# Layer 0 of a two-layer attention and expert kernel on eight cores: two look accumulators by turns in the opening, split output products, GpSimd's sums in another order

## The chip, the cores and the metric

The kernel runs as one program on the 8 cores of one Trainium2 chip. Two batch rows of 1024 tokens are computed; four cores share a row. The cores don't wait for each other in the stage that is changed, and each computes layer 0's attention for its whole row. The metric is the device time of the slowest core, in microseconds (us), as the median of several runs.

## What is computed

```python
x = x + L0_attn(layernorm(x))     # 16 heads of 64, keys and queries through a 64-wide latent, softmax, output product
x = x + L0_ffn(layernorm(x))      # 8 experts, the best 2 of each token
x = x + L1_attn(layernorm(x))     # causal, with rotary parts
x = x + L1_ffn(layernorm(x))      # shared expert and 8 experts, the best 2
...
q = z @ wq @ fcq_w + fcq_b
k = z @ wk @ fck_w + fck_b
v = z @ wv @ fcv_w + fcv_b
scores = jnp.einsum('bihd,bjhd->bhij', q, k) / scale
attn = jax.nn.softmax(scores, axis=-1)
out = jnp.einsum('bhij,bjhd->bihd', attn, v)
return out.reshape(b, n, N_HEAD * D_V) @ fco_w + fco_b
```

Only layer 0's attention and the preparation of its router's logits are touched. The softmax is computed with a shift near each row's maximum, and its sums are taken over all 1024 keys.

## The kernel before, in words

`l0_attention` works in 16 steps g = 0 to 15, each for one pair of heads and one block of 512 queries; two steps in a row (n = g // 2, j = g % 2) form a unit of bookkeeping. A step has eight key tiles kt of 128 keys. The order of all the work is one list, made by `opening()` and `group_of(g, i)` (four groups i = 0 to 3 a step, two tiles each), and every engine walks the same list and does its own part of each item:

- `q`: project the queries of a step into the PSUM bank `work` (TensorE, L846), leading part `q_lead` on ScalarE (L582), rest `q_rest` on VectorE (L694).
- `s`, a look: two matmuls of leading parts only into the PSUM buffer `look` (L859), and a maximum over it on VectorE (`largest`, L700). Eight looks make the row maxima of a step. The looks run ahead of the scores by 12: 12 stand in the opening, and each group of step g holds two that belong to the steps behind.
- `M`, `m`: the maximum of the halves (L705), turned by a small matmul (L949), and `mrow` (L715), which a DMA carries into `q_row`.
- `S`: the scores of one tile into `lane0` or `lane1` (L882; the first two tiles of a step also L891 with `q_row`), and the exponential into `prob[kt]` on ScalarE (L614).
- `V`: the product with the values, into `pv` (L902), two tiles behind; `ut` keeps it at a step's end (L595).
- `a`: VectorE adds `prob[0]` and `prob[1]` into `psum_k` (`first_sum`, L728); GpSimd then adds tiles 2 to 7 one by one (L572). `psum_k` lies in SBUF in spite of its name. Six adds a step, 15 steps; the last step's are done otherwise (`add_last`, L740).
- `l`, `r`, `n`, `g`: the row sums over the partitions, their inverse, `on` = `ut` times the spread inverse (L802, VectorE, both inputs in SBUF), and the output product. `n` stands in the first group of an odd step from g = 3 on.
- `H`, `G`, `B`: products of weights in the opening. `H` (L928) and `B` (L940) write `lane0`, `G` (L934) writes `lane1`.
- `R`, `X`, `P`: the first half of the tokens is normalised ahead of time for layer 0's router and experts. `X` turns it into `work` (L977) and VectorE copies it to `xt` (L820); ScalarE's leading part of `early_x` (L641) comes beside tile 4 of step 13, VectorE's rest (L824) in `P` at the end of step 13.
- Pieces of the expert weights are split beside the tiles 3 and 5 of steps 1, 3 and 5 (`rest_of_piece`, L747, VectorE, all in SBUF).

Where an engine stands in the list is fixed, so an instruction that waits holds back everything behind it on its engine. The semaphores `look_filled` and `look_read` pace the looks, `summed` and `first_summed` the sums.

```python
pool.wait_ge(exp_done, unit_of(g, kt) + 1)
if kt == 2:
    pool.wait_ge(first_summed, g + 1)
else:
    pool.wait_ge(summed, per * g + kt - 2)
nc.gpsimd.tensor_tensor(total, total, prob[kt][:, :, :], ALU.add).then_inc(summed, 1)
```

Of the kernel before, what the change touches and what calls it, by code (L numbers as in the profile page):

```python
# [344 lines left out]
TURN_AT, ROOT_AT, NORMAL_AT, LEAD_AT, EXP_AT = 2, 12, 4, 12, 3  # L345
# [5 lines left out]
LOOKS_AHEAD = 4  # L351


def opening():

    looks = [("s", 0, x) for x in range(LOOKS0)] + [("s", 1, x) for x in range(LOOKS_AHEAD)]
    return ([("q", 0, 0), ("H", 0, 0), looks[0], ("q", 1, 0), looks[1], ("G", 0, 0)] + looks[2:4] + [("B", 0, 0)]
            + looks[4:8] + [("M", 0, 0), looks[8], ("m", 0, 0)] + looks[9:])


def group_of(g, i):

    n, j = divmod(g, 2)
    looks = [divmod(LOOKS0 * (g + 1) + LOOKS_AHEAD + 2 * i + a, LOOKS0) for a in range(2)]
# [5 lines left out]
    if i == 1 and g + 1 < STEPS:  # L370
        out.append(("M", g + 1, 0))
# [31 lines left out]
def l0_attention(nc, m, d):  # L403
    with ExitStack() as ctx:
# [17 lines left out]
        k_step = on  # L422
        ones = sb("ones", [P, 32])
# [117 lines left out]
        def _(pool):  # L541
# [19 lines left out]
            per = NT - 2  # L561
# [12 lines left out]
        @block.scalar  # L574
        def _(act):
# [27 lines left out]
            def exponential(g, kt):  # L603
# [43 lines left out]
            for kind, g, x in order:  # L647
# [5 lines left out]
                elif kind == "H":  # L653
                    for b in range(NBLK):

                        act.wait_ge(shift_filled, b + 1)
                        nc.scalar.activation(m.shift[:, ts(b, BLK)], lane[0][0:H0, b, :], ACT.Identity, bias=m.shift_c[:, 0:1]
# [4 lines left out]
                elif kind == "G":  # L662

                    act.wait_ge(value_filled, 1)
                    nc.scalar.copy(m.g_all[:, :, :].rearrange("p g e -> p (g e)"), lane[1][:, :, :].rearrange("p a n -> p (a n)"))
                    nc.scalar.copy(m.g_last[:, :, :].rearrange("p g e -> p (g e)"), lane[1][:, 1, 2 * E:4 * E]
                                   ).then_inc(value_read, 1)
                elif kind == "B":

                    act.wait_ge(bias_filled, 1)  # L670
                    nc.scalar.activation(m.out_bias[:, :], lane[0][:, 0, 0:1], ACT.Identity, bias=m.bo[:, 0:1]
                                         ).then_inc(value_read, 1)
                    load_exp_table(nc, m)
# [8 lines left out]
        def _(v):  # L682
# [14 lines left out]
            def largest(g, x):  # L697

                v.wait_ge(look_filled, LOOKS0 * g + x + 1)
                nc.vector.reduce_max(mx[g % 2][:, x % 2, :, x // 2], look[:, :, :], AX.X).then_inc(look_read, 1)  # L700
# [57 lines left out]
            def beside(n, at):  # L758
# [20 lines left out]
            for kind, g, x in order:  # L779
# [37 lines left out]
                elif kind == "X":  # L817

                    v.wait_ge(work_filled, work_at[(kind, g, x)] + 1)
                    nc.vector.tensor_copy(xt, work[:, :]).then_inc(work_read, 1)  # L820
                elif kind == "P":

                    v.wait_ge(early_act, LEAD)
                    nc.vector.tensor_tensor(m.early_x[:, 1, :], xt, m.early_x[:, 0, :].bitcast(F32), ALU.subtract  # L824
                                            ).then_inc(early_dve, 1)
# [10 lines left out]
        def _(pe):  # L836
# [13 lines left out]
            def look_at(g, x):  # L850
                if g or x:

                    pe.wait_ge(look_read, LOOKS0 * g + x)
# [3 lines left out]
                for h in R2:  # L857
                    rows = slice(D0 * h, D0 * (h + 1))
                    ins = nc.tensor.matmul(look[:, h, :], q_lead[g % 3][rows, ts(x // 2, P)], m.k_lead[rows, ts(x % 2, BLK)],  # L859
# [3 lines left out]
            def scores(g, kt):  # L863
# [59 lines left out]
            for kind, g, x in order:  # L923
                if kind == "q":
                    query(g)
                elif kind == "H":
                    for b in range(NBLK):
                        nc.tensor.matmul(lane[0][:, b, :], m.shift_w[:, :], m.aq[:, ts(b, BLK)], start=True, stop=True  # L928
                                         ).then_inc(shift_filled, 1)
                elif kind == "G":  # L930

                    pe.wait_ge(m.late_in, 16 * 4)
                    for p in range(PAIRS):
                        ins = nc.tensor.matmul(lane[1][:, p // 4, ts(p % 4, E)], m.fv[:, p, :], m.fo[:, p, :], start=True, stop=True)  # L934
                    ins.then_inc(value_filled, 1)
                elif kind == "B":

                    pe.wait_ge(shift_read, NBLK)
                    for p in range(PAIRS):
                        ins = nc.tensor.matmul(lane[0][:, 0, 0:1], m.fo[:, p, :], m.bv[:, p:p + 1], start=(p == 0),  # L940
# [1474 lines left out]
```

## Time and profile before

| | us |
|---|---|
| median of 3 runs (lowest, highest) | 577.94 (576.31, 610.95) |
| the profiled execution | 576.11 |
| its span on the slowest core (core 0) | 574.4 |
| spans of all cores | 564.0 to 574.4 |
| TensorE / VectorE / ScalarE / GpSimd busy on core 0 | 510.4 / 345.4 / 266.1 / 266.1 |
| layer 0's attention (core 0) | about 22.9 to 373 |

The profiled execution's time is 1.7 us more than its span. Times in the text are us from the start of core 0's span. An instruction's line number is that of the kernel before. "x2" behind a group is the number of instructions merged into it; for TensorE the two matmuls of a pair (one for each head, on half of the array's rows) run side by side.

### The profile page before, as it was taken

How to read it: one execution, taken by the hardware profiler on the slowest of the kernel's cores; microseconds unless marked ns; L12 is line 12 of the kernel's file. 1: busy time of each engine (PE TensorE's matmuls, PEld its weight loads, DVE VectorE, ACT ScalarE, POOL GpSimd, SP SyncE). 2: the span in 40 equal slices, each digit the busy share in tenths (PEclk: the TensorE clock that was granted, in tenths of full speed). 3: DMA queues.
4: the chain of work that ended last, by engine and by line, in shares of the span. 5: the costliest groups of instructions: out<-in, count | busy, mean ns of one | idle time of the engine just before them, and what ended most of it. 6: DMA issues, size and time to landing. Idle time of an engine off the chain costs nothing. (4 is left out here: it accounts for less than half of the span.)

```text
span 574.4 us, 7614 instructions; the slowest of 8 cores (564.0 to 574.4 us)
## 1 busy us (share of the span) xinstructions
PE 510.4 (89%) x2872; PEld 283.9 (49%) x2872; DVE 345.4 (60%) x566; ACT 266.1 (46%) x373; POOL 266.1 (46%) x162
## 2 busy tenths in 40 slices
PE   3865999999999999999999898977888777999998
PEld 2643444444444444444444433355664455555697
DVE  3645787686777766767577757246663676560321
ACT  2521454444534454454554434446453733345743
POOL 0400677967697669667776845032551201123000
PEclk9865999999999999999999988989997977799999
DMA  7201001100100101001001001042001959220000
GB/s 201 82 2 37 2 1 38 39 15 25 38 1 3 37 2 39 1 2 39 0 2 39 1 3 37 1 143 93 1 1 40 249 66 214 40 49 1 1 1 10
DMA packets 13192, 22.93 MB, mean 40 GB/s; under 512 B 5091, under 2 KB 8228, under 8 KB 13028
## 3 DMA queue, kind: packets, MB, share of 16 engines
q1 hardware_dynamic: 13156, 22.44, 15.6%
q8 instruction: 23, 0.38, 0.3%
q14 instruction: 13, 0.11, 0.1%
HBM read 17.44 MB, written 0.26 MB: 31 GB/s over the span
## 5 line engine op out<-in xcount | busy, mean ns | idle before, releaser
L572 POOL TENSOR_TENSOR psum_k<-psum_k,prob 128x1024 f32<-128x1024 f32 x90 | 215.7, 2396 | 107.9 <-DVE psum_k L728 76.9
L700 DVE TENSOR_REDUCE mx<-look 128x2 f32<-128x1024 f32 x128 | 156.6, 1224 | 90.2 <-PE look L859 90.1
L614 ACT ACTIVATE prob<-lane 128x1024 f32<-128x1024 f32 x128 | 124.7, 1022 | 159.3 <-PE lane L882 103.3
L902 PE MATMUL pv<-prob,c_all 128*64 128x512 f32 x512 | 125.3, 611 | 0.0
L859 PE MATMUL look<-k_lead,q_lead 64*128 64x512 f32 x256 | 66.0, 511 | 18.0 <-DVE mx L700 17.7
L859 PEld LDWEIGHTS look<-k_lead,q_lead 64*128 64x128 f32 x256 | 25.1, 193 | 87.5 <-DVE mx L700 61.9
L902 PEld LDWEIGHTS pv<-prob,c_all 128*64 128x64 f32 x512 | 31.4, 137 | 63.1 <-issue 50.4
L882 PE MATMUL lane<-q_lead,step_lead 64*128 64x512 f32 x256 | 51.9, 398 | 0.6 <-ACT prob L614 0.6
L882 PE MATMUL lane<-q_lead,step_rest 64*128 64x512 f32 x256 | 51.4, 393 | 0.0
L882 PE MATMUL lane<-q_rest,step_lead 64*128 64x512 f32 x256 | 51.4, 391 | 0.0
L1863 POOL TENSOR_SCALAR_AFFINE_SELECT prob<-prob 128x176 f32<-128x176 f32 (+2 forms) x32 | 13.9, 434 | 64.8 <-ACT prob L1829 64.8
L1341 POOL TENSOR_TENSOR hid_rest<-hid,hid_lead 128x512 fp32r<-128x512 f32 x16 | 20.6, 1288 | 32.9 <-ACT hid_lead L1281 32.9
L1829 ACT ACTIVATE prob<-ring 128x512 f32<-128x512 f32 (+5 forms) x28 | 18.5, 662 | 29.0 <-PE ring L1704 29.0
L882 PEld LDWEIGHTS lane<-q_lead,step_lead 64*128 64x128 f32 x256 | 24.7, 187 | 8.5 <-ACT prob L614 3.5
L1929 DVE CUSTOM_DVE_ANT_0 ring<-ring,hidden 128x1024 f32<-128x1024 f32 x16 | 19.6, 1236 | 13.8 <-PE ring L1689 13.6
L882 PEld LDWEIGHTS lane<-q_rest,step_lead 64*128 64x128 f32 x256 | 24.9, 187 | 5.0
L882 PEld LDWEIGHTS lane<-q_lead,step_rest 64*128 64x128 f32 x256 | 24.7, 186 | 4.9
L1704 PEld LDWEIGHTS ring<-qq,kk 128*128 128x128 f32 x128 | 19.5, 211 | 9.5 <-DVE mx L1929 3.8
L1704 PE MATMUL ring<-qq,kk 128*128 128x256 f32 (+5 forms) x128 | 23.1, 307 | 1.2 <-DMA qq<-mrow 1.1
L1689 PE MATMUL ring<-kk,qq 128*128 128x512 f32 x32 | 14.9, 568 | 7.7 <-DMA qq<-q_head 4.5
L2116 ACT ACTIVATE silu_t<-hidden_t,b 128x256 f32<-128x256 f32 x36 | 15.0, 473 | 11.6 <-PE hidden_t L2033 11.4
L595 ACT COPY ut<-pv 128x512 f32<-128x512 f32 x16 | 9.4, 588 | 21.7 <-PE pv L902 21.7
(309 smaller groups left out, 706.1 us busy)
## 6 DMA issues: line engine op xcount, KB each, us to landing
w_all<-in_experts SPq DMA_DIRECT2D x9, 512.0 KB, 6.1
rb<-scratch_sums SPq DMA_DIRECT2D x16, 256.0 KB
kk<-k_head SPq DMA_DIRECT2D x4, 512.0 KB, 6.6
whole<-in_experts SPq DMA_DIRECT2D x3, 512.0 KB, 3.7
kk<-kr SPq DMA_DIRECT2D x1, 1536.0 KB, 9.7
cs<-in_cs SPq DMA_DIRECT2D x1, 1024.0 KB, 7.3
hidden<-in_hidden SPq DMA_DIRECT2D x1, 768.0 KB, 8.9
fkb<-in_fkb SPq DMA_DIRECT2D x1, 520.0 KB, 8.8
```

Source lines behind the costliest of these rows:

```text
L572: nc.gpsimd.tensor_tensor(total, total, prob[kt][:, :, :], ALU.add).then_inc(summed, 1)
L614: nc.scalar.activation(prob[kt][:, :, :], lane[kt % 2][:, :, :], ACT.Exp, scale=D0 ** -0.5).then_inc(exp_done, 1)
L700: nc.vector.reduce_max(mx[g % 2][:, x % 2, :, x // 2], look[:, :, :], AX.X).then_inc(look_read, 1)
L859: ins = nc.tensor.matmul(look[:, h, :], q_lead[g % 3][rows, ts(x // 2, P)], m.k_lead[rows, ts(x % 2, BLK)], start=True, stop=True)
L882: ins = nc.tensor.matmul(buf[:, h, :], k[rows, keys], q[rows, :], start=(kt < 2 and i == 0), stop=(kt >= 2 and i == 2), skip_group_check=True)
L902: ins = nc.tensor.matmul(pv[D0 * h:D0 * (h + 1), :], m.c_all[:, kt, :], prob[kt][:, h, :], start=(kt == 0), stop=(kt == NT - 1))
L1341: nc.gpsimd.tensor_tensor(rest[n % R][:, :], hid[n % R][:, :], lead[n % R][:, :], ALU.subtract).then_inc(rest_done, 1)
L1689: ins = nc.tensor.matmul(buf[:, j, :], qq[k % SLOTS][:, x, P:2 * P], kk[k % SLOTS][:, x, ts(j, BLK)], start=True, stop=True)
L1704: ins = nc.tensor.matmul(by_head(item)[:, g, lo:MINE], kk[k % SLOTS][:, g, ts(kt, P)], qq[k % SLOTS][:, g, lo:MINE], start=True, stop=True)
L1829: nc.scalar.activation(prob[at % NP][:, :, lo:MINE], by_head(item)[:, :, lo:MINE], ACT.Exp, scale=SCALE1, **bias).then_inc(exp_done, 1)
L1929: ins = nc.vector.tensor_tensor_reduce(buf, buf, hid, 1.0, -3e38, ALU.add, ALU.max, mx[k % 2][:, x, 1:2])
L2116: ins = nc.scalar.activation(s[u % KEPT][:, i, :], hidden[u % UP][:, i, :], ACT.Silu, bias=m.b1[:, c:c + 1])
```

## The change

1. `lane0` serves as a second look buffer for every other of the first ten looks (`look_of`). `H` moves to `lane1` and `B` to `pv`, so that `lane0` is free. The opening has 10 looks instead of 12; the first two groups of step 0 hold three looks each instead of two.
2. The products `G` are split into two halves, each with its own copy on ScalarE; the exponential's table is loaded behind the second. `B` moves to the end of the opening.
3. VectorE's sum of tiles 0 and 1 goes to a buffer of its own, `first_two`. GpSimd starts with tiles 2 plus 3, adds 4 and 5, then `first_two`, then 6 and 7: still six adds.
4. `early_x`: ScalarE's copy moves from tile 4 of step 13 to tile 7 of step 12, VectorE's rest from the end of step 13 to its first tile; both read `work` instead of `xt`.

```diff
-TURN_AT, ROOT_AT, NORMAL_AT, LEAD_AT, EXP_AT = 2, 12, 4, 12, 3
+TURN_AT, ROOT_AT, NORMAL_AT, LEAD_AT, EXP_AT = 2, 12, 4, 7, 3
...
+LOOKS_OPENING = LOOKS0 + 2
+SUMS = 6
+SUM_OF = {2: 1, 3: 1, 4: 2, 5: 3, 6: 5, 7: 6}
+FIRST_SUM_OF = 4
...
-    looks = [("s", 0, x) for x in range(LOOKS0)] + [("s", 1, x) for x in range(LOOKS_AHEAD)]
-    return ([("q", 0, 0), ("H", 0, 0), looks[0], ("q", 1, 0), looks[1], ("G", 0, 0)] + looks[2:4] + [("B", 0, 0)]
-            + looks[4:8] + [("M", 0, 0), looks[8], ("m", 0, 0)] + looks[9:])
+    looks = [("s",) + divmod(x, LOOKS0) for x in range(LOOKS_OPENING)]
+    return ([("q", 0, 0), ("H", 0, 0)] + looks[0:3] + [("q", 1, 0), looks[3], ("G", 0, 0), looks[4], ("G", 1, 0)]
+            + looks[5:8] + [("M", 0, 0), ("m", 0, 0), looks[8], ("B", 0, 0), looks[9]])
...
-    looks = [divmod(LOOKS0 * (g + 1) + LOOKS_AHEAD + 2 * i + a, LOOKS0) for a in range(2)]
+    if g == 0 and i < 2:
+        looks = [divmod(LOOKS_OPENING + 3 * i + a, LOOKS0) for a in range(3)]
+    else:
+        looks = [divmod(LOOKS0 * (g + 1) + LOOKS_AHEAD + 2 * i + a, LOOKS0) for a in range(2)]
...
+        def look_of(g, x):
+            at = LOOKS0 * g + x
+            return lane[0] if at < LOOKS_OPENING and at % 2 else look
...
-                for kt in range(2, NT):
-
-                    pool.wait_ge(exp_done, unit_of(g, kt) + 1)
-                    if kt == 2:
+
+                pool.wait_ge(exp_done, unit_of(g, 3) + 1)
...
+                nc.gpsimd.tensor_tensor(total, prob[2][:, :, :], prob[3][:, :, :], ALU.add).then_inc(summed, 1)
+                for at in range(2, SUMS + 1):
+                    if at == FIRST_SUM_OF:
+
                         pool.wait_ge(first_summed, g + 1)
+                        part = first_two
                     else:
-                        pool.wait_ge(summed, per * g + kt - 2)
-                    nc.gpsimd.tensor_tensor(total, total, prob[kt][:, :, :], ALU.add).then_inc(summed, 1)
+                        kt = next(kt for kt in SUM_OF if SUM_OF[kt] == at)
+
+                        pool.wait_ge(exp_done, unit_of(g, kt) + 1)
+                        part = prob[kt]
+                    pool.wait_ge(summed, SUMS * g + at - 1)
+                    nc.gpsimd.tensor_tensor(total, total, part[:, :, :], ALU.add).then_inc(summed, 1)
...
-                    act.wait_ge(work_read, work_at[("X", 0, 0)] + 1)
-                    nc.scalar.copy(m.early_x[:, 0, :], xt).then_inc(early_act, 1)
+                    act.wait_ge(early_dve, REST)
+                    nc.scalar.copy(m.early_x[:, 0, :], work[:, :]).then_inc(early_act, 1)
...
-                nc.vector.tensor_tensor(psum_k[n % 2][:, j, :, :], prob[0][:, :, :], prob[1][:, :, :], ALU.add
+                nc.vector.tensor_tensor(first_two[:, :, :], prob[0][:, :, :], prob[1][:, :, :], ALU.add
                                         ).then_inc(first_summed, 1)
...
+                if n == AT_LOGITS and at == NT:
+
+                    v.wait_ge(early_act, LEAD)
+                    nc.vector.tensor_tensor(m.early_x[:, 1, :], work[:, :], m.early_x[:, 0, :].bitcast(F32), ALU.subtract
+                                            ).then_inc(work_read, 1)
...
-                if g or x:
-
-                    pe.wait_ge(look_read, LOOKS0 * g + x)
+                at = LOOKS0 * g + x
+                if at >= LOOKS_OPENING:
+
+                    pe.wait_ge(look_read, at)
+                elif at >= 2:
+
+                    pe.wait_ge(look_read, at - 1)
```

TensorE's order in the opening of `l0_attention`, before (behind a name stands its buffer's number: `lane0`, `lane1` are the two score buffers, `top_q0` the row maxima of step 0):

```order
L928 MATMUL lane0<-aq,shift_w 128x512 x2
L859 MATMUL look<-k_lead,q_lead0 128x512 x2
L846 MATMUL work<-aq,w_all 128x512 x2
L859 MATMUL look<-k_lead,q_lead0 128x512 x2
L934 MATMUL lane1<-prob6,prob7 128x128 x8
L859 MATMUL look<-k_lead,q_lead0 128x512 x4
L940 MATMUL lane0<-bv,prob6 128x1 x8
L859 MATMUL look<-k_lead,q_lead0 128x512 x8
L859 MATMUL look<-k_lead,q_lead1 128x512 x2
L949 MATMUL work<-ident,top_q0 8x128
L859 MATMUL look<-k_lead,q_lead1 128x512 x8
L882 MATMUL lane0<-q_lead0,step_lead 128x512 x2
```

TensorE's order in the same place now, from the second look to the one before the scores:

```order
L888 MATMUL lane0<-k_lead,q_lead0 128x512 x2
L888 MATMUL look<-k_lead,q_lead0 128x512 x2
L871 MATMUL work<-aq,w_all 128x512 x2
L888 MATMUL lane0<-k_lead,q_lead0 128x512 x2
L965 MATMUL lane1<-prob6,prob7 128x128 x4
L888 MATMUL look<-k_lead,q_lead0 128x512 x2
L965 MATMUL lane1<-prob6,prob7 128x128 x4
...
L978 MATMUL work<-ident,top_q0 8x128
L888 MATMUL look<-k_lead,q_lead1 128x512 x2
L969 MATMUL pv<-bv,prob6 128x1 x8
L888 MATMUL lane0<-k_lead,q_lead1 128x512 x2
L888 MATMUL look<-k_lead,q_lead1 128x512 x2
```

The query projection of step 1 has moved behind the third look, the products are in halves, the bias products stand behind look 8, and the scores follow the eleventh look instead of the thirteenth.

GpSimd's order in one step of the attention (the first), before:

```order
L572 TENSOR_TENSOR psum_k0<-psum_k0,prob2 128x1024
L572 TENSOR_TENSOR psum_k0<-psum_k0,prob3 128x1024
L572 TENSOR_TENSOR psum_k0<-psum_k0,prob4 128x1024
L572 TENSOR_TENSOR psum_k0<-psum_k0,prob5 128x1024
L572 TENSOR_TENSOR psum_k0<-psum_k0,prob6 128x1024
L572 TENSOR_TENSOR psum_k0<-psum_k0,prob7 128x1024
```

and now:

```order
L586 TENSOR_TENSOR psum_k0<-prob2,prob3 128x1024
L598 TENSOR_TENSOR psum_k0<-psum_k0,prob4 128x1024
L598 TENSOR_TENSOR psum_k0<-psum_k0,prob5 128x1024
L598 TENSOR_TENSOR psum_k0<-psum_k0,first_two 128x1024
L598 TENSOR_TENSOR psum_k0<-psum_k0,prob6 128x1024
L598 TENSOR_TENSOR psum_k0<-psum_k0,prob7 128x1024
```

The two tiles that came one after the other are one add; the vector sum, which was the first add's input, comes fourth; tile 4 is needed by the second add instead of the third.

## Rows read from the trace of the kernel before

**Rows 1.** Busy us of each engine by stretch, granted TensorE clock, DMA share, GB/s

```profile
40.00:50.00 10.00, 4.44 (x12) 1.48 (x12) 6.02 (x7) 0.00 (x0) 0.00 (x0) 0.50 0.18 51
...
200.00:220.00 20.00, 20.00 (x126) 9.48 (x122) 13.74 (x14) 9.61 (x11) 14.67 (x7) 1.00 0.01 2
...
330.00:340.00 10.00, 9.32 (x44) 3.29 (x46) 6.11 (x7) 2.64 (x4) 2.35 (x1) 0.83 0.01 2
```

**Rows 2.** Timeline of the opening: start, us, engine, line, operation, idle before

```profile
24.37 0.80 PE L859 MATMUL look<-k_lead,q_lead 64*128 64x512 f32 x2
25.21 1.23 DVE L700 TENSOR_REDUCE mx<-look 128x2 f32<-128x1024 f32 x1
27.21 3.62 PE L934 MATMUL lane<-prob 128*128 128x128 f32 x16
33.02 2.76 PE L940 MATMUL lane<-bv,prob 128*128 128x1 f32 x16
42.06 0.80 PE L859 MATMUL look<-k_lead,q_lead 64*128 64x512 f32 x2 [1.32 <-DVE mx L700]
44.90 0.59 PE L949 MATMUL work<-ident,top_q 128*8 128x128 f32 x2
52.64 0.80 PE L859 MATMUL look<-k_lead,q_lead 64*128 64x512 f32 x2 [1.32 <-DVE mx L700]
```

**Rows 3.** Timeline of step 0, first to third group

```profile
58.59 0.50 PE L859 MATMUL look<-k_lead,q_lead 64*128 64x512 f32 x2 [0.38 <-DVE mx L700]
58.98 0.75 DVE L694 SCALAR_TENSOR_TENSOR q_rest<-work,q_bias,q_lead 128x512 fp32r<-128x512 f32 x1 [0.44 <-ACT q_lead L582]
63.22 0.50 PE L859 MATMUL look<-k_lead,q_lead 64*128 64x512 f32 x2
```

**Rows 4.** Timeline of step 6 (to 192.45) and the start of step 7

```profile
175.69 1.94 ACT L614 ACTIVATE prob<-lane 128x1024 f32<-128x1024 f32 x2 [0.54 <-PE lane L882]
177.48 14.97 POOL L572 TENSOR_TENSOR psum_k<-psum_k,prob 128x1024 f32<-128x1024 f32 x6 [3.73 <-DVE psum_k L728]
180.80 1.94 ACT L614 ACTIVATE prob<-lane 128x1024 f32<-128x1024 f32 x2 [3.17 <-PE lane L882]
192.80 1.22 DVE L802 TENSOR_TENSOR on<-ut,rb 128x1024 f32<-128x1024 f32 x1
194.39 1.94 ACT L614 ACTIVATE prob<-lane 128x1024 f32<-128x1024 f32 x2 [0.54 <-PE lane L882]
195.06 1.21 DVE L728 TENSOR_TENSOR psum_k<-prob 128x1024 f32<-128x1024 f32 x1
195.20 0.50 PE L859 MATMUL look<-k_lead,q_lead 64*128 64x512 f32 x2 [0.16 <-DVE mx L700]
199.41 0.50 PE L859 MATMUL look<-k_lead,q_lead 64*128 64x512 f32 x2
```

**Rows 5.** Timeline: VectorE operations with two SBUF inputs, GpSimd beside them

```profile
78.47 0.68 DVE L747 TENSOR_TENSOR w_rest<-whole,w_lead 128x512 fp32r<-128x512 f32 x1
83.16 2.70 DVE L747 TENSOR_TENSOR w_rest<-whole,w_lead 128x512 fp32r<-128x512 f32 x1
87.05 0.51 PE L859 MATMUL look<-k_lead,q_lead 64*128 64x512 f32 x2 [1.07 <-DVE mx L700]
347.71 5.95 POOL L572 TENSOR_TENSOR psum_k<-psum_k,prob 128x1024 f32<-128x1024 f32 x2
351.35 3.39 DVE L802 TENSOR_TENSOR on<-ut,rb 128x1024 f32<-128x1024 f32 x1
```

**Rows 6.** Timeline of the end of step 13 and the start of step 14

```profile
324.54 1.94 PE L902 MATMUL pv<-prob,c_all 128*64 128x512 f32 x8
324.80 2.35 DVE L824 TENSOR_TENSOR early_x<-whole,early_x 128x512 fp32r<-128x512 f32 x1
330.68 0.62 PE L859 MATMUL look<-k_lead,q_lead 64*128 64x512 f32 x2 [1.94 <-DVE mx L700]
331.22 3.46 PE L902 MATMUL pv<-prob,c_all 128*64 128x512 f32 x8
```

More of the change, by code:

```diff
@@ L369, in group_of @@
     out += looks[1:2]
-    if i == 1 and g + 1 < STEPS:
+    if i == 1 and 0 < g < STEPS - 1:
         out.append(("M", g + 1, 0))
@@ L390, in group_of @@
             out.append(("V",) + divmod(NT * g + u, NT))
+        if u % 2 == 0:
+            out += looks[2:3]
+    if i == 1 and g == 0:
+        out.append(("M", 1, 0))
     return out
@@ L422, in l0_attention @@
         k_step = on
+        first_two = sb("first_two", [P, 2, BLK])
         ones = sb("ones", [P, 32])
@@ L656, in _ @@
                         act.wait_ge(shift_filled, b + 1)
-                        nc.scalar.activation(m.shift[:, ts(b, BLK)], lane[0][0:H0, b, :], ACT.Identity, bias=m.shift_c[:, 0:1]
+                        nc.scalar.activation(m.shift[:, ts(b, BLK)], lane[1][0:H0, b, :], ACT.Identity, bias=m.shift_c[:, 0:1]
                                              ).then_inc(shift_read, 1)
@@ L699, in largest @@
                 v.wait_ge(look_filled, LOOKS0 * g + x + 1)
-                nc.vector.reduce_max(mx[g % 2][:, x % 2, :, x // 2], look[:, :, :], AX.X).then_inc(look_read, 1)
+                nc.vector.reduce_max(mx[g % 2][:, x % 2, :, x // 2], look_of(g, x)[:, :, :], AX.X).then_inc(look_read, 1)
             def largest_of_halves(g):
@@ L819, in _ @@
                     v.wait_ge(work_filled, work_at[(kind, g, x)] + 1)
-                    nc.vector.tensor_copy(xt, work[:, :]).then_inc(work_read, 1)
+                    nc.vector.tensor_copy(xt, work[:, :]).then_inc(early_dve, 1)
                 elif kind == "P":
-                    v.wait_ge(early_act, LEAD)
-                    nc.vector.tensor_tensor(m.early_x[:, 1, :], xt, m.early_x[:, 0, :].bitcast(F32), ALU.subtract
-                                            ).then_inc(early_dve, 1)
                     v.wait_ge(work_filled, work_at[(kind, g, x)] + 1)
@@ L858, in look_at @@
                     rows = slice(D0 * h, D0 * (h + 1))
-                    ins = nc.tensor.matmul(look[:, h, :], q_lead[g % 3][rows, ts(x // 2, P)], m.k_lead[rows, ts(x % 2, BLK)],
+                    ins = nc.tensor.matmul(look_of(g, x)[:, h, :], q_lead[g % 3][rows, ts(x // 2, P)], m.k_lead[rows, ts(x % 2, BLK)],
                                            start=True, stop=True)
@@ L927, in _ @@
                     for b in range(NBLK):
-                        nc.tensor.matmul(lane[0][:, b, :], m.shift_w[:, :], m.aq[:, ts(b, BLK)], start=True, stop=True
+                        nc.tensor.matmul(lane[1][:, b, :], m.shift_w[:, :], m.aq[:, ts(b, BLK)], start=True, stop=True
                                          ).then_inc(shift_filled, 1)
@@ L932, in _ @@
                     pe.wait_ge(m.late_in, 16 * 4)
-                    for p in range(PAIRS):
+                    pe.wait_ge(shift_read, NBLK)
+                    for p in range(4 * g, 4 * g + 4):
                         ins = nc.tensor.matmul(lane[1][:, p // 4, ts(p % 4, E)], m.fv[:, p, :], m.fo[:, p, :], start=True, stop=True)
@@ L936, in _ @@
                 elif kind == "B":
-                    pe.wait_ge(shift_read, NBLK)
                     for p in range(PAIRS):
-                        ins = nc.tensor.matmul(lane[0][:, 0, 0:1], m.fo[:, p, :], m.bv[:, p:p + 1], start=(p == 0),
+                        ins = nc.tensor.matmul(pv[:, 0:1], m.fo[:, p, :], m.bv[:, p:p + 1], start=(p == 0),
                                                stop=(p == PAIRS - 1))
```

34 lines of the change are left out of this document (18 added, 16 removed).

## The prediction

> **What bounds the kernel now.** I read the busy shares by stretch first, then the timeline of the opening, then the waits of each engine, and last one even step and the odd step behind it instruction by instruction. The stretches [rows 1] tell three states of the attention stage. From 40 to 50 us TensorE is busy 4.44 of 10 us at a granted clock of 0.50, and VectorE 6.02: nobody is busy, they take turns. From 200 to 220 us TensorE is busy all 20 us while VectorE has 13.7 and GpSimd 14.7: the stage is bound by TensorE, and neither of the others costs anything while it stays out of TensorE's way. From 330 to 340 us it has a stall and a slow stretch again.
>
> The opening [rows 2] shows the turns. A look is two matmuls into the one buffer `look` (0.80 us), then a maximum over it on VectorE (1.23 us); the next look waits until that is read, so looks start 2.12 us apart (42.06, and so on to 52.64). Twelve of them stand ahead of the first scores, which follow the thirteenth at 52.64 us.
>
> **Opening (two accumulators, split products, two looks fewer).** Looks 0 to 9 alternate between `look` and `lane0`, so a matmul no longer waits for the maximum just before it, and VectorE sets the pace. I walk the new order with these durations from look 0 at 24.37 us, whose maximum ends at 26.44. Maxima of looks 1 and 2 end at 27.6 and 28.7 (1.14 us apart when none waits). The second query projection has moved behind look 2, so its rest is at 29.0 to 29.7 and look 3's maximum ends at 30.8. The 16 output-product instructions took 3.62 us in one piece; now one half runs from 28.9 to 30.7, look 4 to 31.5, the other half to 33.3 and look 5 to 34.1, read at 35.4. Look 7 shares `lane0` with it, so it runs from 35.4 to 36.2 and is read, behind look 6, at 37.7. The small matmul of the row maximum (0.59 us at 44.90 before) ends by 38.5 and VectorE's use of it by 38.8. Look 8, the bias products (2.76 us, all of it on TensorE here) and look 9 (0.8) bring TensorE to 42.8, look 9's maximum ends at 44.0, and look 10 with the first scores stands at 44.05 us instead of 52.64: 8.6 us earlier. That is with the 1.2 GHz clock throughout. Before, the clock was at 2.4 GHz between about 30 and 34 us; if it comes as early and stays, products and bias take half and the scores start at 41.75, 10.9 us earlier. I take 9.5. The first row maximum's DMA is issued by 39.9 us, at least 2 us ahead of the row matmuls that need it, as it was far ahead before.
>
> **Step 0 pays part back.** Two looks have moved into step 0 (three in each of its first two groups), back in the single buffer. Looks 12 and 13 now stand back to back, and the rest of query 2 (0.75 us) sits between the maxima of 11 and 12 on VectorE; look 13 waits 1.9 us where look 12 before waited 0.38 [rows 3]. In the second group the sum of the first two tiles (1.21 us in [rows 4]) stands between maxima too, and looks 15 and 16 wait 0.8 and 0.4 us. Summed, the look that opens the third group comes 14.25 us after step 0's start where it came 10.6 us after (52.64 to 63.22). That is 3.65 us with the old clock history, 1.3 us if the scores start at 2.4 GHz, 5 if the stalls keep it slow. I take 3.4.
>
> **GpSimd's sums.** Count and size stay: six adds of 128x1024 a step. But the order changes what is ready. Before, the sum on VectorE, tile 2 and tile 3 let GpSimd run two adds before tile 4 is needed. Now tiles 2 and 3 make one add, the next needs tile 4, and the vector sum comes only fourth. In step 6 [rows 4] the adds ran from 177.48 for 14.97 us, to 192.45. Now the first runs from 177.7 to 180.1, then GpSimd waits: the exponential of tile 4 is the first of the pair that starts at 180.80 and ends at 181.82. Five adds at 2.5 us (14.97/6) from 181.9 end at 194.4. So GpSimd ends each even step about 1 to 2 us later than before.
>
> What stands there? In each odd step from 3 to 13 VectorE multiplies `ut` by `rb` (`on`), two SBUF inputs, at 192.80 here: 0.35 us behind GpSimd's old end. The trace shows what such an operation does when GpSimd is busy [rows 5]: the subtraction of 512 columns takes 0.68 us at 78.47 and 2.70 us at 83.16, and `on` in the last step, started at 351.35 while GpSimd added until 353.66, ended at 354.74 (3.39 instead of 1.22 us), 1.08 us behind GpSimd's end. So `on` of step 7 would end at 194.4 + 1.08 = 195.5 instead of 194.0, 1.45 us late. The same subtraction in the six odd steps 3 to 13 gives 0.83, 0.94, 1.45, 1.45, 0.86 and 0.86 us: 6.4 us. Behind `on` on VectorE stands the maximum for which TensorE's next look already waits (0.16 us at 195.20, [rows 4]), so all of it lands on TensorE. Bounds: 0 (the adds end as before) and 6.4.
>
> The Trainium skill, SBUF — State Buffer, section "SBUF: two separate sides", says that VectorE operations with two SBUF inputs and GpSimd operations that read SBUF exclude each other for a whole instruction; by that rule the 3.39 us is a wait for the end of one add, which this trace bears out, and the change is charged the 6.4 us. If they only shared bandwidth, each `on` would be stretched rather than held back, and the term would be nearer 3 us than 6.
>
> There is a second meeting: after a late maximum the sum of the first two tiles wants to start at about 196.4, just when the exponential of tile 3 (194.39 + 1.94) releases GpSimd. If GpSimd wins, its add runs to 198.8, the sum to 199.9 and the next maximum to 201.1, and TensorE's look, due at 200.9 (199.41 before, plus 1.45), waits 0.2 us; in steps 3 and 5, where a weight subtraction stands there too, up to 1 us. 0 to 2.5 us over six steps; I take 1.0. A gain of the new gap: in step 1 the subtraction at 83.16 falls into GpSimd's wait for tile 4 and takes 0.68, so TensorE's stall of 1.07 us at 87.05 goes: -1.1. In the last step the meeting of `on` and GpSimd was there before and remains, by which add is running: -0.6 to +1.65, taken as +0.5.
>
> **Early layer-1 input (X, P).** The rest of `early_x` moves from step 13's end to its first group and is taken from `work` (PSUM) instead of SBUF. Before, it took 2.35 us at 324.80 beside GpSimd, and TensorE stalled 1.94 us at 330.68; on this core the clock then fell, and eight products took 3.46 us instead of 1.94 [rows 6]. With it gone the next maximum ends 0.6 us ahead of need. Gain 1.9 (cores whose clock stayed) to 3.5 us (this core); I take 3.0. The bank `work` is held longer, but next wanted by a query projection that comes after the new subtraction. ScalarE's copy moves with it, into a pause.
>
> **Sum.** -9.5 + 3.4 + 6.4 + 1.0 - 1.1 + 0.5 - 3.0 = -2.3 us. Six new stalls of about a microsecond may cost TensorE's clock once or so on the slowest of eight cores (1.5 us each time, the excess of the 3.46 us above): +1.2. From the profiled execution, 576.11 us (span 574.4 and 1.7 around it): 575.0 us. That execution is 1.8 us under the shown median of 577.94, so the forecast is 0.2 to 0.5% below before: no change that can be told (a measurement of this kernel tells about 2%).
>
> **Rivals.**
> 1. *The sums don't meet `on`* (GpSimd's second add isn't late, or VectorE gets through): 575.0 - 6.4 - 1.0 - 1.2 = 566.4. For it: the gap of 1.7 us depends on one exponential. Against: the trace has the two 0.35 to 0.85 us apart and the new chain is 1 to 2 us longer. Chance 0.22.
> 2. *Slower: the stalls bring the clock down.* Place: the look behind `on` in steps 3, 5, 7, 9, 11, 13. Price: the stretch at 1.2 GHz seen behind the 1.94 us stall, 1.5 us each. Six make 9 us against the 1.2 in my sum: 582.8. It ends slower than before from two of the six on. For: four cores of eight lost the clock behind that stall. Against: the others kept it, behind the 1.07 us stall at 87 us core 0 kept it, and these are no longer than 1.6. Chance 0.12.
> 3. *The opening gives only half*: look 10 at 44.05 and step 0 cold (+5), with the meetings: 575.0 + 0.9 + 1.6 = 577.5. Chance 0.13.
> My forecast, 571 to 579: 0.53.
>
> **Numbers.** Range 566 to 583: from rival 1 to rival 2. Faster by over 2% (under 566.4) needs rival 1 and a warm opening: 0.09. Slower by over 2%: 0.03. Within: 0.88.
>
> **What would show it.** Right: looks 0 to 9 spaced by 1.2 to 1.9 us; first scores at 42 to 45 us; a wait of about 2 us at the fourteenth look; GpSimd's six adds of an even step split 1 + 5 with 1.7 us between; `on` at 2 to 2.7 us in six odd steps with a look stalled behind each; no stall behind the P products. Wrong: `on` at 1.22 us in steps 3 to 13 (rival 1), a granted clock under 0.95 between 120 and 300 us (rival 2), or first scores after 46 us.

## The result, and the profile after

| | before | after |
|---|---|---|
| median, us (20 runs each) | 578.01 | 581.03 |
| ratio after / before, 95% interval | | 1.0053 (1.0035 to 1.0070) |
| the profiled execution, us | 576.11 | 582.57 |
| its span (slowest core) | 574.4, core 0 | 580.9, core 2 |
| spans of all cores | 564.0 to 574.4 | 569.3 to 580.9 |

The change makes the kernel 0.5% slower: inside 2%, but the interval stands clear of 1. I had forecast 0.2 to 0.5% under before. (In a few executions of either kernel the cores of a die run at a lower clock and some per cent longer: the medians here count them, the ratios don't.)

Core 0 is the slowest core of before and core 2 that of after, so I compare step by step over all eight cores. The mark of a step is its row-maximum matmul (L949 before, L978 after), the first after look 0 being m0, the last m15. The table is worked out from the starts of these matmuls in the profiled executions, as the mean over the eight cores; "end" is where the last step's row sums are done.

| us | before | after |
|---|---|---|
| look 0 to m1 (opening and step 0) | 40.0 | 36.1 |
| m2 to m3 (step 1's weight subtraction) | 19.8 | 18.7 |
| the six spacings with an `on` of the steps 3 to 13 | 20.4 20.4 19.8 19.8 20.4 20.4 | 22.4 22.3 22.4 22.3 21.3 21.3 |
| m14 to m15 (`early_x`) | 21.4 | 18.4 |
| m15 to end | 31.3 | 33.5 |
| end, from the core's start | 370.7 | 375.8 |

All other spacings differ by at most 0.2 us. So 8.0 us are won at three places and 12.9 us lost at seven; the remaining 0.2 us of the 5.1 in the last row are a look 0 that comes 0.4 us later (24.8 for 24.4), less 0.2 won in the other spacings. The cores differ from the start: from look 0 to m0, cores 2, 4 and 6 take 13.6 to 14.1 us, cores 3 and 7 take 10.8. That is only a part of why core 2 (span 580.9 us) is slower than core 7 (569.3): behind the row sums, outside the changed stage, core 2 takes 6.9 us more as well (202.9 against 196.0).

The opening, in the timeline of the changed kernel on core 2 (start, duration, engine, line, operation, idle before it and its releaser), against [rows 2, 3]:

```profile
24.83 0.80 PE L888 MATMUL look<-k_lead,q_lead 64*128 64x512 f32 x2
25.42 0.63 PE L888 MATMUL lane<-k_lead,q_lead 64*128 64x512 f32 x2
...
38.42 0.59 PE L978 MATMUL work<-ident,top_q 128*8 128x128 f32 x2 [2.06 <-DVE top_q L732]
39.66 3.57 PE L969 MATMUL pv<-bv,prob 128*128 128x1 f32 x16
43.16 0.80 PE L888 MATMUL lane<-k_lead,q_lead 64*128 64x512 f32 x2
43.99 1.23 DVE L727 TENSOR_REDUCE mx<-lane 128x2 f32<-128x1024 f32 x1 [3.00 <-PE lane L888]
45.27 0.79 PE L888 MATMUL look<-k_lead,q_lead 64*128 64x512 f32 x2 [1.32 <-DVE mx L727]
...
53.69 0.50 PE L888 MATMUL look<-k_lead,q_lead 64*128 64x512 f32 x2 [1.94 <-DVE mx L727]
```

The second look now follows the first without a wait, and look 10, behind which the scores start, stands at 45.27 (42.01 to 47.19 over the cores); before, they started behind look 12, at 52.64. But the bias products take 3.57 us in front of look 9, and VectorE has nothing to do for 3.00 us because of them. The 1.94 us wait of the fourteenth look is the forecast one; over the cores it is 1.55 to 1.94 us.

Steps 6 and 7 on the same core, against [rows 4]:

```profile
177.83 2.36 POOL L586 TENSOR_TENSOR psum_k<-prob 128x1024 f32<-128x1024 f32 x1 [2.05 <-ACT prob L640]
182.02 4.89 POOL L598 TENSOR_TENSOR psum_k<-psum_k,prob 128x1024 f32<-128x1024 f32 x2 [1.83 <-ACT prob L640]
...
189.58 4.91 POOL L598 TENSOR_TENSOR psum_k<-psum_k,prob 128x1024 f32<-128x1024 f32 x2
192.24 0.75 DVE L721 SCALAR_TENSOR_TENSOR q_rest<-work,q_bias,q_lead 128x512 fp32r<-128x512 f32 x1 [0.18 <-ACT q_lead L608]
192.91 2.66 DVE L830 TENSOR_TENSOR on<-ut,rb 128x1024 f32<-128x1024 f32 x1
194.50 1.94 ACT L640 ACTIVATE prob<-lane 128x1024 f32<-128x1024 f32 x2 [0.54 <-POOL psum_k L598]
195.49 1.21 DVE L727 TENSOR_REDUCE mx<-look 128x2 f32<-128x1024 f32 x1
196.51 2.35 POOL L586 TENSOR_TENSOR psum_k<-prob 128x1024 f32<-128x1024 f32 x1 [2.02 <-ACT prob L640]
196.63 3.31 DVE L751 TENSOR_TENSOR first_two<-prob 128x1024 f32<-128x1024 f32 x1
196.76 0.50 PE L888 MATMUL look<-k_lead,q_lead 64*128 64x512 f32 x2 [1.61 <-DVE mx L727]
197.19 3.46 PE L991 MATMUL work<-on,g_all 128*128 128x512 f32 x4
```

Read it from the top: GpSimd does one add of step 6 and then waits 1.83 us for tile 4's exponential; its last add of that step ends at 194.49; `on`, started in it, ends 1.08 us behind that; the maximum follows, and TensorE's look has waited 1.61 us (0.16 before). Then the second meeting: GpSimd's first add of step 7 starts at 196.51, VectorE's sum 0.12 us later, and it takes 3.31 us instead of 1.21. The last row is the clock: the output product takes 3.46 us.

In steps 3 and 5 the second operation that is held back is another one, the weight subtraction that stands between the maximum and the sum. Step 3 on core 2, and then the same subtraction in the kernel before (core 2 too):

```profile
114.01 2.36 POOL L586 TENSOR_TENSOR psum_k<-prob 128x1024 f32<-128x1024 f32 x1 [2.03 <-ACT prob L640]
114.11 2.80 DVE L770 TENSOR_TENSOR w_rest<-whole,w_lead 128x512 fp32r<-128x512 f32 x1
119.24 0.51 PE L888 MATMUL look<-k_lead,q_lead 64*128 64x512 f32 x2 [0.71 <-DVE mx L727]
```

```profile
116.21 0.68 DVE L747 TENSOR_TENSOR w_rest<-whole,w_lead 128x512 fp32r<-128x512 f32 x1
```

It takes 2.80 us instead of 0.68, the sum behind it its usual 1.21, and a second look waits 0.71 us. In steps 11 and 13 nothing is held back but `on`.

Step 7 again, on core 0:

```profile
190.24 2.66 DVE L830 TENSOR_TENSOR on<-ut,rb 128x1024 f32<-128x1024 f32 x1
194.09 0.50 PE L888 MATMUL look<-k_lead,q_lead 64*128 64x512 f32 x2 [1.61 <-DVE mx L727]
194.52 1.98 PE L991 MATMUL work<-on,g_all 128*128 128x512 f32 x4
```

The stall is the same to a hundredth, the product takes 1.98 us: here the clock stayed at 2.4 GHz. The busy times of core 2 by stretch (TensorE, its weight loads, VectorE, ScalarE, GpSimd, then granted clock, DMA share, GB/s) show it: 0.88 from 190 to 200 us, where core 0 has 1.00.

```profile
190.00:200.00 10.00, 8.39 (x38) 3.59 (x34) 8.98 (x6) 4.73 (x6) 6.69 (x3) 0.88 0.00 1
```

The last step on core 2, against the end of [rows 5]:

```profile
352.22 5.66 POOL L598 TENSOR_TENSOR psum_k<-psum_k,prob 128x1024 f32<-128x1024 f32 x2
353.02 2.65 DVE L763 TENSOR_TENSOR psum_k<-prob 128x1024 f32<-128x1024 f32 x1 [0.85 <-DVE col L1083]
355.60 3.36 DVE L830 TENSOR_TENSOR on<-ut,rb 128x1024 f32<-128x1024 f32 x1
359.10 3.75 PE L991 MATMUL work<-on,g_all 128*128 128x512 f32 x4 [3.78 <-DVE on L830]
```

Two VectorE operations in a row are held back, each by one of the two adds, and TensorE waits 3.78 us for the product's input (2.38 before on core 0). Before, only one of the two was held back: on core 0 the sum took 1.22 us and `on` 3.39. The wait is the same on all eight cores now, and on seven of them the product behind it takes 3.75 us. The clock had fallen here before the change too, though for less long: the product took 2.98 to 3.65 us.

### The profile page after: what moved, and what is told of

It is laid out like the page before. It is cut to its first block and busy times, and to the rows that moved or that the text cites. A ratio compares the mean times of both kernels' runs of the same rounds, so it can differ in the third digit from the quotient of the medians.

```text
span 580.9 us, 7615 instructions; the slowest of 8 cores (569.3 to 580.9 us)
## 1 busy us (share of the span) xinstructions
PE 514.0 (88%) x2872; PEld 286.1 (49%) x2872; DVE 358.6 (62%) x566; ACT 266.3 (46%) x374; POOL 267.3 (46%) x162
## 5 line engine op out<-in xcount | busy, mean ns | idle before, releaser
L727 DVE TENSOR_REDUCE mx<-look 128x2 f32<-128x1024 f32 x123 | 150.5, 1224 | 79.1 <-PE look L888 79.0
L598 POOL TENSOR_TENSOR psum_k<-psum_k,prob 128x1024 f32<-128x1024 f32 x60 | 143.5, 2391 | 52.1 <-ACT prob L640 45.8
L888 PE MATMUL look<-k_lead,q_lead 64*128 64x512 f32 x246 | 61.5, 496 | 14.6 <-DVE mx L727 14.4
L888 PEld LDWEIGHTS look<-k_lead,q_lead 64*128 64x128 f32 x246 | 23.8, 189 | 81.2 <-DVE mx L727 58.3
L586 POOL TENSOR_TENSOR psum_k<-prob 128x1024 f32<-128x1024 f32 x15 | 36.6, 2443 | 57.5 <-ACT prob L640 57.5
L1371 POOL TENSOR_TENSOR hid_rest<-hid,hid_lead 128x512 fp32r<-128x512 f32 x16 | 21.6, 1350 | 33.3 <-ACT hid_lead L1311 33.3
L598 POOL TENSOR_TENSOR psum_k<-psum_k,first_two 128x1024 f32<-128x1024 f32 x15 | 35.7, 2380 | 2.1
L751 DVE TENSOR_TENSOR first_two<-prob 128x1024 f32<-128x1024 f32 x15 | 22.6, 1504 | 0.0
```

The lines of the kernel that those rows point to most:

```text
L586: nc.gpsimd.tensor_tensor(total, prob[2][:, :, :], prob[3][:, :, :], ALU.add).then_inc(summed, 1)
L598: nc.gpsimd.tensor_tensor(total, total, part[:, :, :], ALU.add).then_inc(summed, 1)
L727: nc.vector.reduce_max(mx[g % 2][:, x % 2, :, x // 2], look_of(g, x)[:, :, :], AX.X).then_inc(look_read, 1)
L751: nc.vector.tensor_tensor(first_two[:, :, :], prob[0][:, :, :], prob[1][:, :, :], ALU.add).then_inc(first_summed, 1)
L888: ins = nc.tensor.matmul(look_of(g, x)[:, h, :], q_lead[g % 3][rows, ts(x // 2, P)], m.k_lead[rows, ts(x % 2, BLK)], start=True, stop=True)
L1371: nc.gpsimd.tensor_tensor(rest[n % R][:, :], hid[n % R][:, :], lead[n % R][:, :], ALU.subtract).then_inc(rest_done, 1)
```

## The experiments

The expectations name a theory A and set it against rivals of their own. Theory A: what costs is that GpSimd has only one add ready before tile 4, so that it ends each even step later and then meets `on`. Each kernel was timed beside the kernel before, in 6 to 13 executions; "ratio" is to that, with its 95% interval. The kernel before had a median of 576.6 us in these executions.

**Is it the sums at all? x1: the change with the old sums.**

```diff
-SUM_OF = {2: 1, 3: 1, 4: 2, 5: 3, 6: 5, 7: 6}
...
-                nc.gpsimd.tensor_tensor(total, prob[2][:, :, :], prob[3][:, :, :], ALU.add).then_inc(summed, 1)
+                for kt in range(2, NT):
...
-                nc.vector.tensor_tensor(first_two[:, :, :], prob[0][:, :, :], prob[1][:, :, :], ALU.add
+                nc.vector.tensor_tensor(psum_k[n % 2][:, j, :, :], prob[0][:, :, :], prob[1][:, :, :], ALU.add
```

> The changed kernel with the sums alone put back: VectorE adds tiles 0 and 1 into psum_k, GpSimd adds tiles 2 to 7 in turn. Theory A (GpSimd's later end in even steps meets `on` in six odd steps): `on` at 1.22 us in steps 3 to 13, the spacing of the row-maximum matmuls of odd steps back to 19.8 to 20.4 us, no stall of 1.0 to 1.6 us, the stall of about 1.1 us in step 1 back; about 11 us less on the mean core than the changed kernel, so 568 to 572 us, 1 to 1.5% under before. Rival B (what costs the time is the opening and the clock it leaves, not the sums): `on` may be short, but the time stays within 3 us of the changed kernel, 578 to 584 us.

Measured: 568.37 us, ratio 0.9859 (0.9811 to 0.9908). The place in the timeline of x1, core 2:

```profile
171.08 14.97 POOL L587 TENSOR_TENSOR psum_k<-psum_k,prob 128x1024 f32<-128x1024 f32 x6 [3.77 <-DVE psum_k L744]
186.39 1.21 DVE L823 TENSOR_TENSOR on<-ut,rb 128x1024 f32<-128x1024 f32 x1
188.80 0.50 PE L881 MATMUL look<-k_lead,q_lead 64*128 64x512 f32 x2 [0.16 <-DVE mx L716]
```

GpSimd ends at 186.05, `on` starts at 186.39 and takes 1.21, the stall is 0.16 us again. The six spacings are 20.4 and 19.8 us as before the change, and the last step takes 30.3. The other three parts are worth 1.4%; the new sums take back 1.0053 / 0.9859, that is 2.0%.

**And alone? x2: the kernel before with only the new sums** (part 3 of the change's diff, put into the kernel before).

> The kernel before with the new order of sums alone (VectorE's sum in a buffer of its own, added fourth). Theory A: `on` at 2.05 to 2.7 us in six odd steps, each with a stall of 1.0 to 1.6 us on TensorE, some of them followed by a stretch at 1.2 GHz; 8 to 12 us slower than before, 586 to 590 us. Rival B: within 3 us of before, 575 to 581 us.

Measured: 587.55 us, ratio 1.0177 (1.0124 to 1.0229). Timeline of x2, core 2:

```profile
191.24 4.91 POOL L586 TENSOR_TENSOR psum_k<-psum_k,prob 128x1024 f32<-128x1024 f32 x2
194.58 2.65 DVE L812 TENSOR_TENSOR on<-ut,rb 128x1024 f32<-128x1024 f32 x1
198.42 0.50 PE L869 MATMUL look<-k_lead,q_lead 64*128 64x512 f32 x2 [1.59 <-DVE mx L714]
```

The same meeting, without the new opening, so it doesn't depend on where the opening ends. The loss of 10.2 us (0.0177 of the median) is larger than the 8.0 that the prediction's terms for the sums add up to (6.4 + 1.0 - 1.1 + 0.5 + 1.2).

**What of the new sums? x3: VectorE's sum added second instead of fourth; all else as in the change.**

```diff
-SUM_OF = {2: 1, 3: 1, 4: 2, 5: 3, 6: 5, 7: 6}
-FIRST_SUM_OF = 4
+SUM_OF = {2: 1, 3: 1, 4: 3, 5: 4, 6: 5, 7: 6}
+FIRST_SUM_OF = 2
```

> The changed kernel with one place moved: GpSimd adds VectorE's sum second instead of fourth (tiles 2+3, sum, 4, 5, 6, 7), so that two adds are ready before tile 4. Theory A: GpSimd ends even steps within 0.3 us of before (14.97 us behind its start), `on` at 1.22 to 1.4 us in steps 3 to 13; 568 to 573 us like x1. Rival C (the buffer of its own or GpSimd's start on tile 3 costs, not the place of the sum): stays at 578 to 584 us.

Measured: 569.03 us, ratio 0.9870 (0.9829 to 0.9911). Timeline of x3, core 2:

```profile
171.13 2.36 POOL L586 TENSOR_TENSOR psum_k<-prob 128x1024 f32<-128x1024 f32 x1 [4.27 <-ACT prob L640]
173.64 2.38 POOL L598 TENSOR_TENSOR psum_k<-psum_k,first_two 128x1024 f32<-128x1024 f32 x1
176.16 9.94 POOL L598 TENSOR_TENSOR psum_k<-psum_k,prob 128x1024 f32<-128x1024 f32 x4
186.22 1.22 DVE L830 TENSOR_TENSOR on<-ut,rb 128x1024 f32<-128x1024 f32 x1
```

With two adds ready ahead of tile 4 GpSimd goes through without a gap, ends at 186.10, and `on`, started 0.12 us behind that, takes 1.22. Three numbers in a table are the whole loss. It is the order alone that costs, as in theory A; the buffer of its own and the first add with two `prob` inputs don't, as x3 keeps both.

**Does any earlier place do? x7: added third** (shown against x3).

```diff
-SUM_OF = {2: 1, 3: 1, 4: 3, 5: 4, 6: 5, 7: 6}
-FIRST_SUM_OF = 2
+SUM_OF = {2: 1, 3: 1, 4: 2, 5: 4, 6: 5, 7: 6}
+FIRST_SUM_OF = 3
```

> The changed kernel with GpSimd's adding of VectorE's sum third (tiles 2+3, 4, sum, 5, 6, 7). Theory A (what counts is how many adds are ready before tile 4, one here as in the changed kernel): `on` at 2.05 to 2.7 us, the same six stalls, 578 to 583 us. Rival E (the later the sum stands, the worse; each place costs): halfway, 573 to 577 us.

Measured: 579.04 us, ratio 1.0051 (1.0024 to 1.0078), the same as fourth. Timeline of x7, core 2:

```profile
173.64 2.35 POOL L586 TENSOR_TENSOR psum_k<-prob 128x1024 f32<-128x1024 f32 x1 [2.15 <-ACT prob L640]
177.84 2.35 POOL L598 TENSOR_TENSOR psum_k<-psum_k,prob 128x1024 f32<-128x1024 f32 x1 [1.85 <-ACT prob L640]
188.73 2.66 DVE L830 TENSOR_TENSOR on<-ut,rb 128x1024 f32<-128x1024 f32 x1
```

The gap of 1.85 us ahead of tile 4's add is there, and so is the long `on`. So the sum must stand ahead of tile 4's add; one place behind it is as bad as two.

**Is it the pair of SBUF inputs? x4: the change, with `on` replaced by an operation with one SBUF input.** This kernel leaves the normalisation of the attention output out: VectorE takes a maximum over `ut`, as long as the product (1.21 us), and the output products read a constant.

```diff
-                    nc.vector.tensor_tensor(on[:, :], ut[g % 2][:, :], rb[:, :], ALU.mult).then_inc(norm_done, 1)
+                    if g == 0:
+                        nc.vector.memset(on[:, :], 0.01)
+                    nc.vector.reduce_max(unread[:, :], ut[g % 2][:, :], AX.X).then_inc(norm_done, 1)
```

> The changed kernel, sums as changed; `on` isn't computed: VectorE takes a maximum over `ut` (one SBUF input of the same 1024 columns) in its place and the output product reads a constant, so the normalisation by the row sums is left out. Theory A with its mechanism (two SBUF inputs against GpSimd): GpSimd ends as late as in the changed kernel, but VectorE's instruction takes 1.2 us everywhere, the six stalls go and the one of 3.8 us in the last step too: 565 to 570 us. Rival D (GpSimd's lateness costs by another way, through the exponentials or the row sums): 578 to 584 us.

Measured: 566.99 us, ratio 0.9838 (0.9796 to 0.9880). Timeline of x4, core 2, once in step 7 and once in the last step:

```profile
184.76 4.90 POOL L599 TENSOR_TENSOR psum_k<-psum_k,prob 128x1024 f32<-128x1024 f32 x2
188.10 1.21 DVE L833 TENSOR_REDUCE unread<-ut 128x1 f32<-128x1024 f32 x1
190.36 1.21 DVE L752 TENSOR_TENSOR first_two<-prob 128x1024 f32<-128x1024 f32 x1
...
340.89 5.67 POOL L599 TENSOR_TENSOR psum_k<-psum_k,prob 128x1024 f32<-128x1024 f32 x2
341.71 2.64 DVE L764 TENSOR_TENSOR psum_k<-prob 128x1024 f32<-128x1024 f32 x1 [0.87 <-DVE col L1086]
344.27 1.21 DVE L833 TENSOR_REDUCE unread<-ut 128x1 f32<-128x1024 f32 x1
345.40 3.57 DVE L764 TENSOR_TENSOR psum_k<-psum_k,prob 128x1024 f32<-128x1024 f32 x2
```

In step 7 GpSimd ends at 189.66, 1.56 us after VectorE's operation began at 188.10 (1.58 in the change), and in the last step it adds without a break from 340.89 to 346.56. The operation with one SBUF input takes its 1.21 us in the middle of that, while the sum with two in front of it takes 2.64. So GpSimd's lateness by itself costs nothing (rival D falls). With no `on` held back there is no late maximum, and in step 7 VectorE's sum doesn't meet GpSimd either: the second meeting hangs on the first. From m15 to the end it takes 28.9 us on every core instead of 33.5. (Step 3 alone stays long, 22.6 us: the constant's memset stands there and makes the maximum late, and the weight subtraction takes 2.71 us.)

The replacement differs in its output as well: a single column instead of 1024. That this isn't what frees it is shown by `q_rest` at 192.24 in the change, which writes 512 columns to SBUF, with one of its large inputs in PSUM and the other in SBUF: it takes 0.75 us in the middle of a GpSimd add, as it did at 58.98 in [rows 3] with GpSimd idle. The Trainium skill, SBUF — State Buffer, section "SBUF: two separate sides", says that a VectorE operation with two SBUF inputs and a GpSimd operation that reads SBUF shut each other out for the whole instruction, and names VectorE's 2-port performance mode as the other case. For the operations here the trace agrees: 2.64 us with two SBUF inputs, 1.21 us with one.

**What are the other parts worth? x5: the kernel before with parts 1 and 2 alone** (the opening, step 0 and the split products of the change's diff)**, x6: with part 4 alone** (`early_x`).

> The kernel before with the opening alone changed (two look accumulators, split products, ten looks ahead, three looks in the first groups of step 0). If the parts add up as the stage tables of the changed kernel say: the stretch from the first look to the row-maximum matmul of step 1 is 36 to 37 us on the mean core instead of 40.0, everything behind it as before, so 3 to 4.5 us faster than before, 572 to 574 us. My forecast's own term was 6.1 us (570.5).

> The kernel before with the early_x part alone changed. The spacing of the last two row-maximum matmuls goes from 20.5 or 22.2 us to 18.4 on every core, so 2 to 3.5 us faster than before, 573 to 575 us. Rival: the slow stretch only moves to another stall, and less than 1 us is left.

Measured: x5 572.56 us, ratio 0.9920 (0.9887 to 0.9952); x6 572.53 us, ratio 0.9918 (0.9895 to 0.9941), 0.5 us under its expected range. From look 0 to m1, x5 takes 35.9 us on the mean core (40.0 before). In x6 the spacing m14 to m15 is 18.4 us (21.4 before): the 3.0 us are there, and nothing behind gives them back, so the rival by which the gain only moves on falls. By the medians x6 wins 4.1 us; 0.5 us more of it stand in the last step (30.8 us for 31.3), the rest has no place yet. The product of the two ratios is 0.9839, inside x1's interval: the parts add up.

**Can the opening give more? x8: x3 with the bias products moved out of the opening, to between looks 12 and 13 of step 0.**

```diff
-            + looks[5:8] + [("M", 0, 0), ("m", 0, 0), looks[8], ("B", 0, 0), looks[9]])
+            + looks[5:8] + [("M", 0, 0), ("m", 0, 0), looks[8], looks[9]])
...
+            if g == 0 and i == 0:
+                out.append(("B", 0, 0))
...
-                    pe.wait_ge(value_read, 3)
+                    pe.wait_ge(value_read, 2)
...
+                elif kt == 0:
+                    pe.wait_ge(value_read, 3)
```

The last two pieces move TensorE's wait for the bias result to be read from the first scores to the first product with the values.

> x3 (the sum added second) with the bias products moved out of the opening into step 0, between looks 12 and 13, where TensorE stalls 1.5 to 1.9 us. They took 3.3 to 3.6 us on TensorE between looks 8 and 9 with VectorE idle 3.0 us. Theory: look 10 starts 2.5 to 3 us earlier, step 0 is 0 to 2 us longer, 1 to 2.5 us faster than x3 on the mean core: 566 to 568.5 us. Rival: the clock, which falls and rises by TensorE's pauses, takes it back and the time stays within 1 us of x3 (569.0).

Measured: 565.81 us, ratio 0.9811 (0.9770 to 0.9852), the lowest median of all and just under its expected range; it beats both kernels. Timeline of x8, core 2, from the opening's last look to the fourteenth look:

```profile
38.84 0.80 PE L890 MATMUL look<-k_lead,q_lead 64*128 64x512 f32 x2 [2.03 <-DVE mx L729]
...
44.37 0.51 PE L890 MATMUL look<-k_lead,q_lead 64*128 64x512 f32 x2 [0.67 <-DVE mx L729]
44.81 2.68 PE L973 MATMUL pv<-bv,prob 128*128 128x1 f32 x16
47.42 0.80 PE L890 MATMUL look<-k_lead,q_lead 64*128 64x512 f32 x2
```

The scores follow the look at 38.84 instead of 45.27. The products fill the place where the fourteenth look waited 1.94 us, and that wait is gone. On the mean core look 10 starts 3.7 us earlier than in x3, more than the 2.5 to 3 expected, and step 0 gives 0.8 of it back: from look 0 to m1 it takes 33.1 us on the mean core, 2.9 less than in x3. Of the whole time less is sure: the medians of x8 and x3 differ by 3.2 us, but their intervals overlap, and the mean core takes 559.4 us in x8 (6 executions) and 560.6 in x3 (5), only 1.2 us less.

## Why the prediction was right and wrong

The sign was wrong: 575.0 us forecast, slightly under before, 581.03 measured, 0.5% above; that is over the 571 to 579 that I called my forecast, and inside the outer range of 566 to 583. I had also called a change of this size one that can't be told; with 20 runs of each kernel it was. The mechanisms were the forecast ones; five terms of the sum were mis-sized, and because the sum was a small rest between large gains and losses, that turned its sign. In the order of the prediction, with the mean of the eight cores as measured:

| step of the prediction | forecast | measured | |
|---|---|---|---|
| opening, first scores earlier | -9.5 | -8.3 | too large |
| step 0 pays back | +3.4 | +4.4 | too small |
| `on` meets GpSimd, steps 3 to 13 | +6.4 | +6.5 | right |
| second meeting | +1.0 | +2.4 | too small |
| step 1's subtraction | -1.1 | -1.1 | right |
| `on` in the last step | +0.5 | +2.2 | too small |
| `early_x` | -3.0 | -3.0 | right |
| TensorE's clock behind the six new stalls | +1.2 | +1.8 | too small |
| sum | -1.1 | +4.9 | |

- **Opening.** Step that failed: "2.76 us, all of it on TensorE here" and "I take 9.5". The look ahead of the first scores stands 19.2 us behind look 0 on the mean core (17.4 to 21.0) instead of 27.5. The walk at 1.2 GHz gave 8.6, close to the 8.3 that came; I went above it for a clock that might rise early. It did rise early on cores 3 and 7, but for the bias products it was down again on every core, from the first or within the first few, and they took 3.32 to 3.57 us where the row of before had 2.76, of which part had been at the higher clock. The looks were not spaced by 1.2 to 1.9 us either: on the mean core it was 0.5 us (looks 0 and 1) to 4.1 us (looks 8 and 9, over the bias products).
- **Step 0.** Step that failed: "I take 3.4". From look 0 to m1 3.9 us are won, so 4.4 of the 8.3 went back. The largest stall stands where the walk put it (1.55 to 1.94 us for 1.9 at the fourteenth look); looks 15 and 16 waited 0.3 us or less where the walk had 0.8 and 0.4, and even so the walk's 3.65 us were too few. I had allowed for 5 with the clock at 1.2 GHz and chose under the walk. Where exactly the last 0.7 us go isn't shown. x5, with this alone, wins 4.1 there. This is rival 3, *the opening gives only half*, nearly in full, and it came together with the meetings.
- **GpSimd's sums and `on`.** The forecast delays, added to 1.22 us, make durations of 2.05, 2.16, 2.67, 2.67, 2.08 and 2.08 us; the rows have 2.13, 2.15, 2.66, 2.66, 2.08 and 2.08. The stalls rose from 0.68, 0.68 and four times 0.16 to 1.60, 1.61, 1.61, 1.61, 1.02 and 1.02. That the delay follows GpSimd's end to 0.1 us in all six is what a wait for that end gives and a sharing of bandwidth doesn't. x1, x3 and x7 show the cause, x4 the kind of operation that it takes. Rival 1 fell.
- **Second meeting.** Step that failed: "I take 1.0". Without a clock fall steps 3 and 5 take 22.2 us and steps 7 and 9 take 21.6, that is 0.9 and 0.3 us more than the longer stall of `on` accounts for; 2.4 us in all, at the upper bound of 2.5. In steps 7 and 9 it is the sum (3.31 us), which GpSimd beat by 0.12 us, as in the walk. In steps 3 and 5 it is the weight subtraction (2.80 us instead of 0.68), for which the walk had "up to 1 us": these two steps alone cost 1.8 us, more than the 1.0 taken for all six.
- **Last step.** Step that failed: "taken as +0.5". The bounds went to 1.65; measured 2.2. I had looked at `on` alone. Now the first of the late sums (L763) is held back in front of it too, and the stall grows by 1.4 us, inside the bounds; the other 0.8 us are a clock that stays down longer behind it, in the output product and the eight products that follow, for which the bounds had nothing.
- **Clock.** Rival 2 in part: 12 of the 32 stalls of 1.6 us (steps 3 to 9, eight cores) are followed by a step that is 0.7 to 1.4 us longer, one or two on each core, and none of the 16 of 1.02 us. I had reckoned with one on the slowest core; the rival with six. Its sign, a granted clock under 0.95 between 120 and 300 us, did not come: it was 0.98 to 0.99 on all cores.
- **early_x.** 21.4 to 18.4 us on the mean core, and x6 confirms it alone.

The table's sum compares one execution of each kernel; the medians of 20 differ by 3.0 us. Over many executions the mean core takes 570.3 us before (39 executions, from the experiments) and 574.1 after (19), 3.8 us more. The 1.1 us between that and the table's 4.9 can't be placed with two profiles.

## What to carry to other kernels

Before reordering the sums of a slow engine, count how many of its operations can run without the next unsure input: here two in place of one, ahead of tile 4, is about 2% of the whole kernel. A VectorE operation with two SBUF inputs that starts while GpSimd adds is a wait for the end of that add, priced as that end plus about its own length (1.08 us for one of 1.22 here); look for a second one that the first pushes into the next add. And where a forecast is a small rest between gains and losses of ten us, the choices inside the bounds decide the sign: the walked 8.6 and 3.65 us alone, in place of 9.5 and 3.4, would have brought the sum from -1.1 to about 0. Take the walked value unless a row pulls it away.

## What was not expected of the hardware

- Behind a stall of 1.61 us TensorE's granted clock falls on some cores and not on others, with the same instructions in front: 3.46 against 1.98 us for the output product in step 7 on cores 2 and 0. In x3, with stalls of 0.16 us in these steps, core 2's granted clock from 120 to 300 us is 1.00:

```profile
120.00:300.00 180.00, 178.19 (x1032) 83.31 (x1032) 124.95 (x143) 89.08 (x103) 133.83 (x57) 1.00 0.07 19
```

- The same opening takes between 10.8 and 14.1 us from look 0 to the first row maximum on different cores of one execution, in x8 as well (10.8 on five cores, 13.8 on one). In the change the second look of core 2 takes 0.63 us and the third 0.79, the same two on core 3 0.40 and 0.50: there TensorE's clock was at 2.4 GHz from the first look on.
- The bias products have a single column each, and cost nearly as much as products of 128. Their starts stand 0.21 us apart at 1.2 GHz and 0.11 us apart at 2.4 GHz, and so do those of the split products `G` with 128 columns. Sixteen of a single column took 3.57 us on core 2 of the change; in x8 the clock fell within them on core 2 (2.68 us) and stayed high on core 6 (1.95 us).
